# Attention stage of a graph network: paired statistics, direct index columns, e read from PSUM

**Profiler page.** One profiled execution on the slowest core, in us unless ns is written; L12 is line 12 of the kernel. 1 busy time (PEld: TensorE's weight loads), 2 busy tenths in 40 slices (PEclk: granted clock), 3 DMA queues, 4 the chain that ended last, 5 costly groups with the idle time before them and its releaser, 6 DMA issues. The chain is left out here.

```text
span 3843.0 us, 68774 instructions
## 1 busy us (share of the span) xinstructions
PE 2679.5 (70%) x16255; PEld 2067.9 (54%) x16255; DVE 2821.0 (73%) x10751; ACT 1552.5 (40%) x3221; POOL 2373.4 (62%) x1826
## 2 busy tenths in 40 slices
PE   6668888774999688888887677783444278886332
PEld 1256777663666565565654455553333277776221
DVE  8868888874788699999997799883444388885332
ACT  0012222221445588888886344441111066663000
POOL 3587777776888677774322555543556555552787
PEclk9877888876777799999998799995555588886555
DMA  9556666667333477777764677765777532221222
GB/s 320 163 104 129 132 130 132 123 118 67 78 77 71 143 226 219 222 223 211 208 202 142 183 221 225 214 180 162 205 208 207 151 81 73 74 74 36 61 62 46
DMA packets 575757, 566.81 MB, mean 147 GB/s; under 512 B 409420, under 2 KB 465158, under 8 KB 574851
## 3 DMA queue, kind: packets, MB, share of 16 engines
q1 hardware_dynamic: 359425, 393.50, 36.7%
q0 software_dynamic: 185600, 85.32, 13.1%
q10 hardware_dynamic: 30594, 86.60, 6.6%
HBM read 344.66 MB, written 259.93 MB: 157 GB/s over the span
## 5 line engine op out<-in xcount | busy, mean ns | idle before, releaser
L536 POOL DMA_INDIRECT x_table<-l_tot,l_to x200 | 403.8, 2019 | 127.1 <-DMA x_table<-l_tot,l_to 66.8
L1283 POOL DMA_INDIRECT edge_rows<-x_table,dst_i x200 | 242.7, 1214 | 282.3 <-SPq L1255 195.0
L1871 POOL DMA_INDIRECT out_dram<-edge_rows,end_i x200 | 239.1, 1196 | 246.1 <-issue 156.1
L1524 POOL DMA_INDIRECT l_x<-x_table,l_idx x200 | 254.0, 1270 | 218.6 <-issue 188.1
L639 PEld LDWEIGHTS l_plook<-deg_h,l_hot 128*125 128x125 f16 x3200 | 322.0, 154 | 96.9 <-issue 96.6
L639 PE MATMUL l_plook<-deg_h,l_hot 128*125 128x196 f16 x3200 | 331.0, 272 | 45.3 <-DVE l_sq L764 31.1
L1524 POOL DMA_INDIRECT l_x<-out_dram,l_idx x200 | 245.8, 1229 | 181.3 <-issue 173.5
L518 POOL DMA_INDIRECT l_x<-in_x_dram,dst_i x200 | 249.9, 1249 | 141.1 <-DMA l_x<-in_x_dram,dst_i 76.7
L967 POOL DMA_INDIRECT out_dram<-l3b_o,l3b_idx x200 | 241.9, 1210 | 117.6 <-issue 112.7
L1359 PE MATMUL n_pt<-ident,n_c 128*96 128x128 f32 x1566 | 208.9, 277 | 128.2 <-ACT n_c L1337 123.9
L1337 ACT ACTIVATE n_c<-n_x,n_shift,n_rstd 128x96 f32<-128x96 f32 (+1 forms) x783 | 290.1, 458 | 11.5 <-DVEq L1434 11.5
(11 more groups left out here) (280 smaller groups left out, 7526.1 us busy)
## 6 DMA issues: line engine op xcount, KB each, us to landing
n_x<-x_table SPq DMA_DIRECT2D x145, 384.0 KB, 3.2
x_table<-in_x_dram SPq DMA_DIRECT2D x16, 2343.8 KB
n_ag<-agg_table SPq DMA_DIRECT2D x97, 384.0 KB
x_table<-n_x SPq DMA_DIRECT2D x97, 384.0 KB
f_table<-n_f ACTq DMA_DIRECT2D x97, 384.0 KB, 3.8
agg_table<-zeros ACTq DMA_DIRECT2D x48, 768.0 KB, 4.7
l_row<-in_dst_dram SPq DMA_DIRECT2D x101, 244.1 KB
n2b_ft<-f_table SPq DMA_DIRECT2D x49, 384.0 KB
```

Source lines behind the costliest of these rows:

```text
L536: pool.indirect_dma_start(x1, bass.IndirectOffsetOnAxis(ap=to[g % R][:, u:u + 1], axis=0), TOT[g % R][:, u, :], None, compute_op=ALU.add). ...
L1283: pool.indirect_dma_start(U[:, t, 0:D], None, x2, bass.IndirectOffsetOnAxis(ap=dst_i[:, t:t + 1], axis=0)).then_inc(s_xd, 16)
L1524: pool.indirect_dma_start(X[at.slot][:, u, :], None, table, bass.IndirectOffsetOnAxis(ap=idx[at.slot][:, u:u + 1], axis=0)).then_inc(s_gat ...
L1871: pool.indirect_dma_start(out, bass.IndirectOffsetOnAxis(ap=end_i[:, t:t + 1], axis=0), U[:, t, 0:D], None, bounds_check=top, oob_is_err=F ...
```

**Starting point.**

| | before |
|---|---|
| time, median of 3 runs (lowest to highest) | 3835.39 us (3833.75 to 3843.37) |
| the profiled execution's own time | 3844.71 us |
| its span | 3843.0 us |
| mean granted TensorE clock | 0.793 |
| busy in the whole span | PE 2679.5, DVE 2821.0, ACT 1552.5, POOL 2373.4 us |
| first and last gather of the attention stage start at | 3058.7 and 3477.4 us |
| first and last product of k and q start at | 3086.4 and 3511.7 us |

**Task.**

```python
# h = relu(layernorm(x)); H = 8 heads of D = 12 features; src, dst: the ends of each edge
Q_h = (h @ Wq + bq).reshape(N, H, D)
K_h = (h @ Wk + bk).reshape(N, H, D)
V_h = (h @ Wv + bv).reshape(N, H, D)
E = (edge_attr @ We + be).reshape(-1, H, D)
score = K_h[src] * Q_h[dst] / sqrt(D)
score = score * E
score = exp(clip(score.sum(-1, keepdims=True), -5.0, 5.0))
msg = V_h[src] * score
wV = segment_sum(msg, dst, num_segments=N)
Z = segment_sum(score, dst, num_segments=N)
out = x + (wV / (Z + 1e-06)).reshape(N, H * D)
```

**Change tried.** Statistics of the attention stage are taken for two groups in every even step (groups n and n+1), and ScalarE takes both roots there; normalization stays at one group a step. GpSimd's gathers read their offsets from the columns of the whole index array in place of a small tile that VectorE copied for each group, and their loop is written out in full. ScalarE copies q alone from PSUM; the second product reads e from its PSUM bank and multiplies with 1/sqrt(12) as well, so the clamp takes one operation in place of two. The bookkeeping of `pipeline` counts the steps of a whole turn, since steps now differ.

```diff
--- before.py
+++ after.py
@@ -93,9 +93,10 @@
     head = 2 * R
     tail = max(head, (items - 1) // R * R)
     for i in range(head):
-        before = me.n if me else 0
+        if i == head - R:
+            before = me.n if me else 0
         step(At(i // R, i % R))
-    per_turn = R * (me.n - before) if me else 0
+    per_turn = me.n - before if me else 0
     count = me.n if me else 0
     if tail > head:
         with eng.Fori(head // R, tail // R) as t:
@@ -1525,6 +1526,16 @@
                                                 bass.IndirectOffsetOnAxis(ap=idx[at.slot][:, u:u + 1], axis=0)).then_inc(s_gat[at.slot], 16)
             pipeline(pool, GR, 0, step)
 
+        def gather_direct(pool, X, table, s_done, s_gat):
+
+            for g in range(GR):
+                if g >= R:
+                    pool.wait_ge(s_done, g - R + 1)
+                    seen(pool)
+                for u in range(GT):
+                    t = GT * g + u
+                    pool.indirect_dma_start(X[g % R][:, u, :], None, table, bass.IndirectOffsetOnAxis(ap=src_i[:, t:t + 1], axis=0)).then_inc(s_gat[g % R], 16)
+
         def stats_both(v, me, T, at, src_rows):
 
             one = lambda u: src_rows[:, u, :] if u < GT else U[:, bass.ds(GT * at.n + u - GT, 1), 0:D].rearrange("p a d -> p (a d)")
@@ -1941,21 +1952,21 @@
             C = [sb(f"l3_c{k}", [EP, 2 * GT, D], c=c) for k in range(2)]
             HT = [sb(f"l3_ht{k}", [D + 1, 3, GE], c=c) for k in range(2)]
             EA = [sb(f"l3_ea{k}", [EP, GT, D], c=c) for k in range(R)]
-            QE = sb("l3_qe", [EP, 2, GT, D], c=c)
+            QE = sb("l3_q", [EP, GT, D], c=c)
             KQ = sb("l3_kq", [EP, GT, D], c=c)
             SC = sb("l3_sc", [EP, 2, GT, HEADS], c=c)
             M = [sb(f"l3_m{k}", [EP, GT, WU], c=c) for k in range(2)]
             S = [sb(f"l3_same{k}", [EP, GT, EP], c=c) for k in range(R)]
             ROW = [sb(f"l3_row{k}", [EP, GE], I32, c) for k in range(R)]
-            idx = [sb(f"l3_idx{k}", [EP, GT], I32, c) for k in range(R)]
             norm = [Norm(f"l3{k}", c, EP, 2 * GT) for k in range(2)]
             pT = pb("l3_pt", [D, 3, 512], c)
             pKQEV = pb("l3_pk", [EP, 4, 512], c)
             pU = pb("l3_pu", [EP, 512], c)
             s_one, s_vs = sem("l3_ones"), sem("l3_steps")
             s_row, s_ea, s_gat = ring_sems("l3_row_loaded"), ring_sems("l3_attr_loaded"), ring_sems("l3_gathered")
-            s_staged, s_same, s_c, s_sc, s_m, s_v = (sem(f"l3_{n}") for n in ("staged", "same_ready", "normed", "scores_ready", "messages_ready", "values_made"))
+            s_same, s_c, s_sc, s_m, s_v = (sem(f"l3_{n}") for n in ("same_ready", "normed", "scores_ready", "messages_ready", "values_made"))
             s_t, s_at, s_h, s_ah, s_p, s_qe, s_ex, s_u, s_uc = (sem(f"l3_{n}") for n in ("turned", "attr_turned", "h_ready", "attr_copied", "projected", "qe_copied", "exp_ready", "summed", "sums_kept"))
+            pair_from = lambda at: [at, at.back(-1)] if at.pair() == 0 else []
             ea_groups = A["edge_attr_96"].rearrange("(g u p) k -> p g u k", u=GT, p=EP)
 
             with nc.Block() as block:
@@ -1973,7 +1984,7 @@
 
                 @block.gpsimd
                 def _(pool):
-                    gather_src(pool, X, out, idx, s_staged, s_c, s_gat)
+                    gather_direct(pool, X, out, s_c, s_gat)
 
                 @block.scalar
                 def _(act):
@@ -1986,7 +1997,8 @@
                             ready(act, s_at, o)
                             act.activation(HT[o.pair()][0:D, 2, :], pT[:, 2, 0:GE], ACT.Copy).then_inc(s_ah, 1)
                         if is_item(at, GR):
-                            norm[at.pair()].root(act, half_count(at), EP, 2 * GT)
+                            for q in pair_from(at):
+                                norm[q.pair()].root(act, half_count(q), EP, 2 * GT)
                         o = at.back(3)
                         if is_item(o, GR):
                             ready(act, s_u, o)
@@ -1995,7 +2007,7 @@
                         if is_item(o, GR):
                             ready(act, s_p, o)
                             free(act, s_sc, o, 1)
-                            act.activation(QE[:, :, :, :].rearrange("p a u d -> p a (u d)"), pKQEV[:, 1:3, 0:GT * D], ACT.Copy).then_inc(s_qe, 1)
+                            act.activation(QE[:, :, :].rearrange("p u d -> p (u d)"), pKQEV[:, 1, 0:GT * D], ACT.Copy).then_inc(s_qe, 1)
                             ready(act, s_sc, o)
                             free(act, s_u, o, 2)
                             act.activation(M[o.pair()][:, :, D:WU], SC[:, 0, :, :], ACT.Exp).then_inc(s_ex, 1)
@@ -2054,8 +2066,6 @@
                     me = Steps(v, s_vs)
                     for k in range(2):
                         v.memset(HT[k][D:D + 1, :, :], 1.0).then_inc(s_one, 1)
-                    for n in range(AHEAD):
-                        stage_src(v, idx, At(0, n), s_staged)
 
                     def bank(j):
                         return by_tile(pKQEV[:, j, :])
@@ -2070,27 +2080,25 @@
                             v.tensor_tensor(by_head(Mo[:, :, 0:D]), by_head(bank(3)),
                                             Mo[:, :, D:WU].rearrange("p u (h a) -> p u h a", a=1).to_broadcast([EP, GT, HEADS, HD]), ALU.mult).then_inc(s_m, 1)
                         if is_item(at, GR):
-                            stage_src(v, idx, at.back(-AHEAD), s_staged)
                             landed(v, s_row, at)
                             free(v, s_u, at, R)
                             same_target(v, S[at.slot], ROW[at.slot], at.n).then_inc(s_same, 1)
-                            landed(v, s_gat, at, 16 * GT)
-                            stats_both(v, me, norm[at.pair()], at, X[at.slot])
+                            for q in pair_from(at):
+                                landed(v, s_gat, q, 16 * GT)
+                                stats_both(v, me, norm[q.pair()], q, X[q.slot])
                             apply_both(v, me, norm[at.pair()], at, X[at.slot], C[at.pair()], s_t, s_c)
                         o = at.back(2)
                         if is_item(o, GR):
 
                             ready(v, s_qe, o)
-                            me.done(v.tensor_tensor(KQ[:, :, :], bank(0), QE[:, 0, :, :], ALU.mult))
+                            me.done(v.tensor_tensor(KQ[:, :, :], bank(0), QE[:, :, :], ALU.mult))
                             me.settle()
-                            me.done(v.tensor_tensor(KQ[:, :, :], KQ[:, :, :], QE[:, 1, :, :], ALU.mult))
+                            me.done(v.scalar_tensor_tensor(KQ[:, :, :], KQ[:, :, :], SCORE, bank(2), ALU.mult, ALU.mult))
                             me.settle()
                             me.done(v.tensor_reduce(SC[:, 1, :, :].rearrange("p u h -> p (u h)"), KQ[:, :, :].rearrange("p u (h d) -> p (u h) d", d=HD),
                                                     mybir.AxisListType.X, ALU.add))
                             me.settle()
-                            me.done(v.tensor_scalar(SC[:, 1, :, :], SC[:, 1, :, :], SCORE, 5.0, ALU.mult, ALU.min))
-                            me.settle()
-                            v.tensor_scalar(SC[:, 0, :, :], SC[:, 1, :, :], -5.0, None, ALU.max).then_inc(s_sc, 1)
+                            v.tensor_scalar(SC[:, 0, :, :], SC[:, 1, :, :], 5.0, -5.0, ALU.min, ALU.max).then_inc(s_sc, 1)
                     pipeline(v, GR, 3, step, me)
 
         carry_block(U, WU, "l3")
```

**Outcome.** Run time went up by 1.8%.

The changed kernel took 3904.27 us (median of 4 runs, 3902.01 to 3916.57) against 3839.07 us for the kernel before, timed beside it. The ratio is 1.0177, with a 95% interval from 1.015 to 1.0204: 1.5 to 2.0% slower, where no clear change was forecast, and above the range that was given.

A forecast was written before the change was run, and what follows sets the result against it. VectorE was taken to set the attention stage's pace, 17.4 us for two groups. Terms -1.3 + 0.9 + 0.7 gave +0.3 us a pair, 8 us in all: 3844 us, range 3818 to 3880.

The forecast's parts named there:

- What VectorE saves: Attention stage, VectorE per two groups: root waits, scalings and index copies removed, 1.3 us, or 33 us over 25 pairs.
- What goes back at full clock: Odd steps: VectorE ready 4.0 us after the last clamp, score products start at 4.9 us, so 0.9 us goes back.
- The clock: Even steps: TensorE idles about 3 us; 1.2 GHz meets transposes and first projections, about 0.7 us more per pair.
- The forecast's way to a slower end: Clock stays low through the odd step's projections, about 1.2 us more a pair, giving 3873 us; slower had chance 0.38.
- The halved table loads: Table loads in the attention stage lie ahead of waits, so halving them is worth nothing.
- The start: First statistics of the attention stage also wait for a second group's gathers, costing a few us.

**Why the prediction was wrong.**

- **Main cause.** Taking the statistics of two groups in even steps makes VectorE's even steps long and its odd steps short. In the long step TensorE runs out of work ahead of the transposes, mostly for 2.9 to 3.3 us, and behind that gap it runs at 1.2 GHz through the projections and sums of the next step, the short one, in which VectorE waits for just these. VectorE's waits for the copied q went from 21.8 to 123.3 us. Pairing alone, without the rest of the change, took 3910.62 us (ratio 1.0216); the rest of it (direct gathers, e from PSUM, one clamp) without the pairing took 3818.87 us (ratio 0.9979). With 20 matmuls added in TensorE's gap, and nothing else, the changed kernel took 3823.91 us and the granted clock was 1.00 in seven of eight windows through the stage (0.93 in the other), in place of 0.64 to 0.76.
- **What VectorE saves: right in size.** The forecast took 1.3 us for two groups, or 33 us over 25 pairs, off VectorE: the wait for the root, one scaling and one index copy. The waits grew by 123.3 - 21.8 = 101.5 us and the stage, from its first to its last product of k and q, only by 70.6 us, so by the difference some 31 us were saved. The three terms as the forecast named them come to 1.5 us (0.73 + 0.42 + 0.36); the index copy held up the operation behind it by only 0.07 us (3305.70 to 3305.77), and with that 1.3 us come out. With the statistics spread evenly, one group ahead in every step, the whole kernel took 3803.95 us (0.9931): about 26 us of gain can be kept, and the stage from first to last product was 31.7 us shorter than before (393.6 against 425.3 us).
- **What goes back at full clock: the start right, the wait 0.4 us short.** In an odd step VectorE has no statistics to take and is ready for the products of k and q before TensorE and ScalarE have delivered. The forecast let these products start 4.9 us after the last clamp of the scores and wait 0.9 us. With TensorE kept at 2.4 GHz by the added matmuls they started 4.9 us after it (3305.93 against the clamp's end at 3301.00) and waited 1.32 us, as VectorE was ready after 3.6 us and not 4.0 us. So uneven steps cost something at full clock too: the stage took 413.4 us from first to last product there, and 393.6 us with the statistics spread evenly.
- **The clock: the step that failed.** The forecast saw the idle time of some 3 us and the fall of the clock, but let it slow only the transposes and the first projections, for 0.7 us a pair. That size came from a gap of 1.53 us in the kernel before, behind which the transposes took 1.65 us in place of 1.06 us; there the clock was back after three of the twelve projections. In the changed kernel the lower clock lasted through all the projections and sums of the odd step: 0.63 us in place of 0.38 us for one projection, 1.90 us in place of 1.04 us for the sums, these in all 20 odd steps from 3098.70 to 3488.46 us. It cost VectorE a wait of 4.63 us in place of the 1.32 us at full clock, 3.3 us more in a pair where the forecast had 0.7 us, and some 80 us in all. The Trainium skill, in "TensorE: Matmul & The Clock Gate", section "What's actually happening", says that "the default state is throttled, and activity releases the throttle". The trace agrees as far as the added matmuls show it: with more work to do TensorE was the faster one, with a granted clock of 1.00 in place of 0.64 to 0.76.
- **The forecast's way to a slower end was the right one, but mis-sized.** It was that the clock stays low through the odd step's projections, priced at 1.2 us more a pair and 3873 us. The kernel before held the better price: in a step at the lower clock its sums' copy started 7.3 us after the exponential (3313.54 to 3320.81), in a fast step 3.9 us. That difference of 3.4 us is about what each pair then paid (3.3 us). The rows of before, TensorE behind the gap of 1.53 us and ScalarE in the step at the lower clock:

```profile
3297.53 0.63 PE L2033 MATMUL l_pk<-We,l_ht 97*125 97x96 f32 x2
3297.95 0.43 PE L2031 MATMUL l_pk<-WkV,l_ht 97*125 97x96 f32 x2
...
3313.54 0.23 ACT L2001 ACTIVATE l_m<-l_sc 125x32 f32<-125x32 f32 x1 [2.21 <-DVE l_sc L2093]
...
3320.81 0.52 ACT L1993 ACTIVATE edge_rows<-l_pu 125x416 f32 x1 [3.40 <-PE l_pu L2041]
```

- **The halved table loads: worth nothing, as forecast.** In 200 us, 23 loads for the root and 23 for the exponential became 10 and 10, of 1.28 us each, with no gain to be seen: they had stood ahead of waits (in one step before, ScalarE still waited 0.46 us for the statistics behind one load and 2.21 us for the scores behind the other). The Trainium skill, in "ScalarE: Activation LUTs", section "What ACT_TABLE_LOAD costs", gives about 1283 ns for one load, and the trace has 1283 ns.
- **The start.** The first product came 34.5 us after the first gather in place of 27.7 us, as the first statistics waited for two groups: "a few us", as said. With the statistics taken one group a step it came after 29.9 us.

**What to carry to other kernels.**

In a pipeline that passes a unit of work back and forth between engines, batching two units in one step saves the waits inside that step but gives the other engines a long and a short step in turn; take the batched work one step ahead in equal parts instead. Before pricing an idle gap of TensorE, look in the trace for the longest stretch at the lower clock and price the gap at that, over everything that the slow stretch feeds. When a gap can't be closed, matmuls with unused results in it can be worth more than they cost.

**What the runs showed of the hardware.**

- The stretch at the lower clock was longer than the gap ahead of it. In the 21 even steps from 3091.18 to 3501.43 us of the changed kernel TensorE idled 1.69 to 3.27 us ahead of the transposes, and the slow stretch that followed lasted 9.9 to 15.4 us, in which it worked almost without pause, before its matmuls were fast again (slow from 3299.00 to about 3309, from 3278.69 to about 3291.5). In 7 of the 21 the transposes right behind the gap were still fast (1.06 us, behind gaps of 1.69 to 3.25 us), in the others slow; the projections after them were slow each time.
- The one clamp of the scores that replaced two operations took longer and varied. It has the shape of the second one before, which took 180 to 183 ns. The two views of these lines, after and before (ns min/median/max):

```profile
L2101 DVE TENSOR_SCALAR l_sc<-l_sc x50: 181/281/612, 3075.4 to 3571.4; 125x32 f32<-125x32 f32 x50
```

```profile
L2093 DVE TENSOR_SCALAR l_sc<-l_sc x50: 180/181/183, 3088.4 to 3513.7; 125x32 f32<-125x32 f32 x50
```

It took longer only where a gather was running on GpSimd when it started, and then it ended within 0.03 us of the gather's end, as here, at 3360.31 and 3360.33 us:

```profile
3359.99 0.32 DVE L2101 TENSOR_SCALAR l_sc<-l_sc 125x32 f32<-125x32 f32 x1
3359.12 1.21 POOL L1537 DMA_INDIRECT l_x<-out_dram,src_i  x1 [8.66 <-DVE l_c L1553]
```

Of the 50 clamps after, 44 met a gather, and 35 of these took over 0.2 us; the six behind the last gather took 0.18 us. In the kernel before 98 of the 100 clamps ran between gathers, and all took 0.18 us. With the pairing alone, which keeps both clamps and the old gathers, two of 100 met a gather, and just these took 0.44 us. So in these runs the longer time goes with a gather at that moment, and comes with the old clamp and the old gathers too; why nine clamps that met one stayed at 0.18 us is not shown. At 0.16 us a group above the 181 ns (a mean of 340 ns between 3200 and 3400 us) it is a small term, about 8 us of the stage at most.
